# Two pre-norm transformer layers in one launch: instruction orders laid anew, with 45 steps of idle identity products on TensorE

### Which function is being tuned?

```python
x = x + L0_attn(layernorm(x))          # 16 heads of 8, rotary                       (chain s1)
x = x + L0_xattn(layernorm(x), ctx)    # 16 heads, 4 key heads, rotary               (chain s2)
x = x + L0_ffn(layernorm(x))           # 8 binary trees of depth 7, silu, one path   (chain s3)
x = x + L1_attn(layernorm(x))          # 16 heads, each row keeps its 32 top scores  (chains s4, x, g, s4t)
x = x + L1_xattn(layernorm(x), ctx)    # tanh-entangled query, one head of 128       (chain e)
x = x + L1_ffn(layernorm(x))           # 8 dense causal heads of 64 (d) + 8 heads on 32 routed tokens (r, m)

def top_k_attention(q, k, v):          # the costliest: 8 x 16 units of 256x256 scores
    scores = einsum('bhqd,bhkd->bhqk', q, k) / sqrt(8)
    topv, topi = top_k(scores, 32)
    return einsum('bhqk,bhkd->bhqd', softmax(sparse(topv, topi)), v)
```

### What was edited?

A new stream `w` with one kind of step, `heat`, is put into TensorE's order alone (the character `t`), 45 times. A heat step multiplies the 128x128 bf16 identity by itself eight times into the bank that the next user of the ring is to get, after a wait for that bank's last user; nothing reads the products, no semaphore is raised, and the bank is not counted as used. The strings of all five engines are also replaced by others: the same steps, each chain's own in the same sequence, but interleaved otherwise between chains (VectorE's new string first differs in its second character, TensorE's in its fourth). Of the 45 heat steps, 14 stand among the first 83 of TensorE's 1577 steps, 19 between there and step 832, and 12 behind.

```diff
 RING = 3
+HEAT = 8
...
-         "m": [("pick", 0), ("xg", 0), ("g", 0), ("p", 0), ("p", 1), ("rT", 0), ("s", 0), ("t", 0), ("o", 0), ("avT", 0), ("z", 0), ("y", 0)]}
+         "m": [("pick", 0), ("xg", 0), ("g", 0), ("p", 0), ("p", 1), ("rT", 0), ("s", 0), ("t", 0), ("o", 0), ("avT", 0), ("z", 0), ("y", 0)],
+         "w": [("heat", 0)]}
 ORDERS = {
...
-    "dve": ("!$$$$$$$$!!%#######%%%#%%%&&&&&&&&&&&&&&&%%%%%%%%%%%%%%%%&!/12&&&&&&&44444444&&&&&&&&&6666666666666666/12!&&&&&&&&&&&&&>&&&@ACD"
...
+    "dve": ("!%$$$$$$$$######!#!%%%%%%%%%%%%%%%%#%%%%%&&&&&&&&&&&&&&%&&/12&&&!44444&&&&44&&&&&4&&&&6666666666666666/12&&&&&&&&&&&&>&&&&@ACDC"
...
-    "pe": ("#$(#$&&&&&&&&&&&&&&&&7*,,,,,-,,,,-,,,.-,,,,-...(01#&&3&&&&&4&&&&&&&&&$*,,,,,-,6,666,666-6,6,66,66,666-.,,9,,..-;;;;.<;;;;=0<1;;="
...
+    "pe": ("#$(tt#$tt&&&&&&&&&&&&&&&&t7*t,t,,,t-,,,,.-,,,,.,-,,,.(-.t01#ttt&&3&&4&&&&&&&&&&&&&tt*$,,,,666-666,66,66,66,666-6,,,,..9-,,,,.;;;;"
...
 def banks_of(c, kind, i):
 
-    if c in ("x", "g"):
+    if c in ("x", "g", "w"):
         return []
...
 def share_banks(order):
 
-    place, previous, last = {}, {}, [None] * RING
+    place, previous, last, ahead = {}, {}, [None] * RING, {}
     for c, b, kind, i in order:
+        if c == "w":
+            ahead[b] = len(place) % RING, last[len(place) % RING]
         for use in ([("fold", 0)] if (c, b, kind) == ("e", 0, "xT") else []) + banks_of(c, kind, i):
             at = len(place) % RING
             place[c, b, use], previous[c, b, use], last[at] = at, last[at], (c, b, use)
-    return place, previous
+    return place, previous, ahead
...
-    place, previous = share_banks(order_of("pe"))
+    place, previous, unused = share_banks(order_of("pe"))
...
+                def heat(c, b, kind, i):
+                    at, ahead = unused[b]
+                    if ahead:
+                        pe.wait_ge(*freed(*ahead))
+                    if b == 0:
+                        pe.wait_ge(ready["identb_made"], 1)
+                    for i in range(HEAT):
+                        pe.matmul(ring[at][:, 0, 0:P], identb[:], identb[:], start=True, stop=True)
+
-                run("pe", {"s1": attn, "s2": attn, "s3": tree, "s4": prep, "s4t": tail, "e": entangled, "r": route, "d": dense, "m": sparse,
+                run("pe", {"w": heat, "s1": attn, "s2": attn, "s3": tree, "s4": prep, "s4t": tail, "e": entangled, "r": route, "d": dense, "m": sparse,
                      "x": search, "g": gather})
```

More of the change, by code:

```diff
@@ L129 @@
 ORDERS = {
[L130 to L162, removed]
@@ new lines @@
+    "sp": ("!!!!!!!!%%%2+%%%55+5:%%%2+2555K:KK%%%2555+:%%%+KKK%%2%555+:K2KK%%%555+:KKK2555:%%%+K2KKV555:VKKK5V55:KKKVVKKKVVssVssssss"),
+    "pool": ("!$%%%!$%)%%!/246666666666666666555)$%8%%!/26666666666666666>)A45EEE55EEEEEHKK8K/$26666666666666666QQQ%QQQQ%%Q4QQQQ>5R55)R!R8QQQQ"
+             "AQQQQQQQRR$/EE%EEEQRQQQQEEQQE%%RQQQQRQQ26666666666666666QQQQ)RQQQQHQQQRQ>RQQQKRQQQQQ!KQQQQRRQQQQ$RQQQQ%AQQQQR/%%RQQQQEE4E5QQQQ5E"
+             "EKR!)ERR5QQQ8QMQQQQEERQQQQRQQQQ26666666666666666QQRRQQRQQQQQQQQ/HRQ>RQQQQQKRQQRKQQQQAQQQQR4QQQQR$%QQ%Q%5EQE55QQQREEQERK)E2REE8QQ"
+             "QQ6666666666666666QQQQRQQQQRQQMRQQRQQQQQRQQQ>RQQQQQQQQRHQRQQQQQQQ!QRQQQ/RRKQQQQRQQQQKQQRQQK4QQQQ555RRQQQQQQQQAMR$8%QQ%EEEEQQRQQQ"
+             "QREEQQEERQQ2%666666666)QQQR6666666QQQQQRQQQQR>QQHRQQQQQQRQQQQR/QQQQKRQQQQKRQQQQARRQQQQ45QQQQRQQQEEERQ55EQQQQEREEEQQQQV2866666666"
+             "66666666RKRQQQMXQQQQQRQQQQRQQQQRQQQQVR>QQQQRQQQQHRRQQQKQQQQQRK^QQQQRRQQQQAQQQQXRcRQQQQ4RQQ5KeQQcQQQQRVEE5eQQQcREE5EEEEQRQQQQQQQR"
+             "QMHeRQQQQ8cQQQQR^eKQRQQQQQQQKKRQQQQXRcQQQQReQQQQR>cQQQQReQQQQcRRQQQQecVQQQReQQQQQ^QQQQXRRcQQQQRecQQQQMRecQQQQAecQQQQRRRQQQ^EEQEE"
+             "QQQEQREeQQEQERQVXQQQQQQQQaRcRHQQQQRRQQQQKceKKQiQQQRecQQQQRVecQQiQQmRQQReQQ^QQQMQRXQQQQRcQQQRQecQQQQRecRQQQVXQeQQQQcRmQQQQRe^QQQQ"
+             "RQQQQiaRQQQQcRQQRmcQQeQQQQReQQQQcRiRQQQQec^emRciaMecVeXcecm^eicmiecacemeciem"),
@@ new lines @@
+    "dve": ("!%$$$$$$$$######!#!%%%%%%%%%%%%%%%%%#%%%%%&&&&&&&&&&&&&&%&&/12&&&!44444&&&&44&&&&&4&&&&6666666666666666/12&&&&&&&&&&&&>&&&&@ACDC"
+             "CCCCCGH6666666666666666!/12QQCQQQQQQQQ&>&&&&&&&&&&&&&&&QQ@6666666666666666AQQQQQQQQ!QQQCQD/CCCCQQQCCCQ1Q2QQQQQQ&Q&&&&&&&&&&&G&&&"
+             "&HQQQQQQQQQQ>QQQQQQQQQQQQQ@QQQQQQQA!QQQQQ/QCQDQQCCCCCCCQQ&M&&&&&&&&1&&&Q&&&QQ&6666666666666666QQQ2QQQQQQ!QQQQQGQQQQHQQQQQQQ/QQQQ"
+             ">QQQQQQ@QAQQ1OQQQQQCQQDQQQQQCQCCCCCC2QQ&&Q&&&&&&&&&&&&&&QQ6666666666666666QQQQQQQQQQQQQGQMHQQQQQQQQQQ>QQQQQQQQQQQQQQQQ@Q/QQQQQQQ"
+             "QQQQQQQQQQAQQQQOQ1QQQ6666666666QMQ266666C6QDQCCCCCCCQQQQQQQ&&&&&&&&&&&&&&&Q&QQQQGQQQQQQQQQ>HQQQ@QQAQQQQOQQQQ/QQQQQQQ1QQQV2QQQQQQ"
+             "QQCQQDQCCCCCCQQQQCQQQQ6666666666666QQ66V6GMHQQQQQQQZQQQQQQQQQQQQ]QQ>QQQQQQQ^Q@QQOQVAQQQQQQQQQQQQQQQcQQZQQQdQeQQcQC]Q^QDdQCecQQQC"
+             "CCCCCQQQQQQQGQQHdQMQce66666666666Q66666QQQQdQVeQQQQQQQQQQcQQQQQQQdQeQ>cQQQQZdQQecQQhQQQdQ@e]^cQQQOAdQQQeQQQQQQQQcQZQhQdQecMQ]QQd"
+             "^ceQQQVQdQeQcQCQOQQdDeQQCCCCCCQQQQQQQQQQQQGCQQQHcVQQQdQQQQecQQQZahQQidQceQQQQQd]Qei^cQQQQdQQeZQQQMnQQpQQQcQQ]QhdOQe^cQQQVdQecQQs"
+             "QQdQeQQcQQQQdQeiQnQQpQQZQQQQsQQcQQQQ]Qd^cQQienQhQQdpQeQcQQQdQecasdQeQQciMdehcOVnidcepasdZec]^dnepicsdecnhpdcesadeincpdsenphs"),
@@ new lines @@
+    "act": ("$4C#%%%#($%%*7,,,%,-,,,,.-,,,,.,-,,,.-(.0#355*$,,,,%-,,,,%-%,,,,..9-,,,,.;;;;-<.;;;;0<;;;;==<;5;;;=<=3?(*#4,,,,B,-7,5DC55CCCCCCC"
+             ",,-,,,,IJKK.-,,,K,9.-L..$;;;0;<;;;;%;<;=;;3%%QQQQ<;;R;;4==7(<=5QQQ55Q?QQQQRS*R,,,,QS-#,,,,,,QQQ-,,..RBS-QQQQ,,$.,,RS9-QQQQ.RDC%T"
+             "CCCS0%C%CCCSQQQQRQ;;;Q;QQR(<QQQQ;;;;SU=R<;;*QQQS;;Q3R<;;;==;QQQQ<SI=,,,,RTQQQJUS?Q-KR,Q,,SQQ,Q-,R,,K,QQQS7#Q.RQQQQ$TS-.RU,%QQQQ,"
+             "%S,R%,QQSQQ.BK-.SRQQQQTURQQQ4QDCCCC5055SCCCQQQQSRRC*L(S,,QQQ,,,9Q-R.,,QQQQS#,-,RTQQQS,,,;Q;S;QQ-.RQQ;<;;;,NU.;QQR<,,,S=;;;QQ=R;-"
+             "QQQ.<;;S;;=QTQR<(=SQQQ0RI3QQQQU?JRKS7KQQQSQRSQTQQQKSU4RBQQQQR$5SQQQQ%%SDCR55QQQCCCQCSRQQQQCCC*RTU39SQQQQ,,,,;LR,-,,%;QQQQS;;R<Q;"
+             "S;;QQQ,;SQQ<=;R=;;;;<QQT;R;S;-NQQ<=Q=QRQQQ,,S,QR.UQ,?SQQQRQSQQQR,T,-UQ.,S.I,QQQRJQQQQ-K.S#QRQQQSSRK7TQQQQ0RSQQQQR4SUQQQQS5K5QQQQ"
+             "RRSTQQQ(U5QRLQQQQSB$%9R%SDC%CCC;;;QQQQ;RCSCCQQQQRQQS<;;;;<QQR;;;;QQQT=*S=<;QR;;;,SQQQ,QR,=<=QQQQ,SU-,?CS,,,QQQN-.R,.,,,3ITQR,-QQ"
+             "QQ,,S,JR-..QQQQ4URSKQQQQKKSSQQQQ07RSQQQQTRRQQUQQSB5RQQQQSRSDCC55LCCQQQQRTCUCCQQQQSSQQQQRW9XRY;;;;CQQQ<;;S;QRZQSQQ;[=QQQQTRQS;3<;"
+             ";;QQQRSQU<=;;;QQQ;RQS<==QQQQSR?NTRW7USQQQQRSQQQQIJKRKSQQQQSRQQQQRXYQKQQQ_SRcBTSQQQQSURZ4SdQQQQRc[5L5fQQQQRQQQQgT5dSDCcRQCCQQSQCC"
+             "CCCURSfQQQQQQQQRdgScRQQQSQTS9IfURd`;QQQQWJ;;;KR<;;;;KKSgf_=QQQQQQQQ<;gRSc;;;RTXYSQQ<;;QQ;=SR;QQQQ=Ud<R=SNcQQQQSfRQQQQZdTcRg[fQQQ"
+             "QSg?RdQQQQS`cUfgRdSWSQQQQQQQQXRYTf_gRcQQQQZS[URdSQQQQLcRfQQQQSdcgfNgSQQQQRdTcBfRSQQQQdRgSDCCCCUCQQQQQQRS`QQSCCRQQQTQSfR_g`aWQQQQ"
+             "cQQQQSRSdXYURcQIQQQRJQQQSKQZS[KKfbgRdcQQQQjkfRQQQQTgSdllcWSfRQQQQUXYdgRSQQZTmUfnQQoRg_SqNSQQQQR[QQcQQ`LSRdQQQcSfQTRrQQQQdcgURfQQ"
+             "QdjkllScgWQQRQQQfSRdgmSXnQQQQoYqRrSQQQQZf_QQQ`gaRQTjR[cSklQQQQUlRSQQQQdcSmSnoQQQQfTRdqRcSgQQQQrfRdSUcgfQQQQSdjgkllf_Rc`SbmTgaUdN"
+             "cfnjodcWqgrfXYdZc[kllgfjmdngobqf_r`ckllgdmcnofqadrcjgkllfdmbgncojqfrdkllgfmgnoqr"),
@@ new lines @@
+    "pe": ("#$(tt#$tt&&&&&&&&&&&&&&&&t7*t,t,,,t-,,,,.-,,,,.,-,,,.(-.t01#ttt&&3&4&&&&&&&&&&&&&tt*$,,,,666-666,66,66,66,666-6,,,,..9-,,,,.;;;;"
+             "-<.;;;;0<1;;;;==<;&&;&&;&&;&=&&<&&&=&3&&&?@(#*4,,,,,B-C7D,CCtCCFCFCCFFFF,FF,6-6666,,,,66I66J666666.-6,,,,.9-L..$;;;0;1<;;;;;tP<;"
+             "=;;3<;;PP;;4==(<7=&&&&&&&&&&&&&&&&S?t*@66666P6666666666P6,,,,S-#,,,,,,P-S,,..B-,,$.,C,S9-Dt.CCPCSTCFFP0C1CCFFSFF;FFPP;;;(S<;;&;;"
+             "&&&&&&&&&&&&&&U&=t<;;SP*;P;3T<;;;S=;=<I=,,,P,?SJU-SP,,,,,,-SP,,7P#@.S$T-,.SPU,,P,St.-BP.SCTUDS4PCCCCF0&F&&&&&&&&1&&&C&&&FFCC&SP6"
+             "666666666666666*L(S,,,,,SPP-9FF.,,,,#FS-T,,PF,S;;.;-PU;t<;;;,tN;.S<,,P,=;;;P;=-S.<;;;;T=SP(<=03PtSIJ?PU@7SSOP1TUS4BtCPDS$PPCCCSC"
+             "FF&&C&&&&&S&&&&F&&&&&CCF*S666666666F66P66666TtU39PF,,,,P;,L-SF,,;;;tt<S;;F,P;;PS<=;P=;;;;;<S;T;-N<Ut=,P,=S,,.SP?SPP,,-TU.,S.I,PJ"
+             "S-P.@7t#SSPTt0PSUtS4t1SPPLOPST(USP6666666666BP$66666C6SD9CCCC;FtF;;;CPFSCCF&&&&&F&&P&&&&&&S&&&S<T;;;;F<F;;F;;=*P=;P<;S;;,,,<=S,="
+             "U,-SPP?,,,@N-P.,.,,,3,IT-SOP,,,J-.U.S407SPSPP1STUSPBPCDSPSCCCFCFTLtCCCPSFFU66F6666666666666P6SFFFPWt9XY;;;;S<;;;ZPS;[P;=TS<3;;;S"
+             "PU<=;;;]SP;P<==SW?TNPU@S7IPOSPJSXYPS_PSTcBPSUZS4dS[PcCL]PTfSDPgdCPcSCCFFCCCCFFUFFFPFSfSdPPgtc6666666S6666666T66SUt9Ifd`;PWJS;;;P"
+             "<;;;;gf=_S<;PgPc;T;;SXYU;<;=;;SP=dP<NS=cSfTZdScgP[hPfU?gdS@]`cSPfPgOdWSXPPTYf_gcSZPhU[dScL]fSdPcSgPfNgdTcBCUfOdSDPgCSPCCCCFF`FSF"
+             "PPCStCFFFTPFSft_`gUWcSPtPdSXYcISJPZPS[ThtfbgdcjkSftPgd]llcWSfUPXYdgmSPZPTUfngSop_Nq[ScLP`P]ShdOScTPfrdScsgtUfPdPjkllcWgSfdgmSXnP"
```

(2 more changed lines are left out.)

### Where does the old version spend its time?

One profiled execution on the slowest core, in us unless ns is written; L12 is line 12 of the kernel. 1 busy time (PEld: TensorE's weight loads), 2 busy tenths in 40 slices (PEclk: granted clock), 3 DMA queues, 4 the chain that ended last, 5 costly groups with the idle time before them and its releaser, 6 DMA issues. The chain is left out here.

```text
span 1421.2 us, 25210 instructions
## 1 busy us (share of the span) xinstructions
PE 1115.4 (78%) x7256; PEld 749.8 (53%) x7256; DVE 1140.0 (80%) x4070; ACT 810.0 (57%) x2063; POOL 796.3 (56%) x1542
## 2 busy tenths in 40 slices
PE   2468788987887777747876766788898889999997
PEld 1133354464554445434544545665677667767775
DVE  3624344999999999999999998989999999996331
ACT  0124455485756764754675565748667666665553
POOL 5213365565664584346446565765668775666642
PEclk7575887598877878767887877978999989899998
DMA  6021212110130030013003000000200000000000
GB/s 170 1 26 25 24 27 46 28 21 5 27 45 3 18 54 3 1 32 41 2 6 86 35 5 23 24 4 13 64 5 1 13 16 9 2 9 5 5 9 8
DMA packets 51752, 33.35 MB, mean 23 GB/s; under 512 B 6240, under 2 KB 50016, under 8 KB 51104
## 3 DMA queue, kind: packets, MB, share of 16 engines
q1 hardware_dynamic: 51616, 31.76, 11.1%
HBM read 11.42 MB, written 1.05 MB: 9 GB/s over the span
## 5 line engine op out<-in xcount | busy, mean ns | idle before, releaser
L1040 DVE MATCH_REPLACE8 f_rest<-f_m,f_rest 128x256 f32<-128x256 f32 x768 | 307.9, 408 | 0.0
L1037 DVE MAX8 f_m<-f_rest 128x8 f32<-128x256 f32 x768 | 284.0, 411 | 0.0
L771 POOL TENSOR_TENSOR f_prob<-f_prob,f_prest 128x512 f32<-128x512 f32 x128 | 163.3, 1276 | 118.2 <-ACT f_prest L1328 115.5
L843 DVE TENSOR_REDUCE f_s_nmax<-f_ring 128x2 f32<-128x512 f32 x256 | 158.0, 679 | 51.9 <-PE f_ring L1405 51.5
L1117 ACT ACTIVATE f_s_pt<-f_ring 128x512 f32<-128x512 f32 x256 | 140.9, 607 | 55.9 <-PE f_ring L1429 42.3
L1405 PE MATMUL f_ring<-f_s_ks,f_s_qs 72*128 72x256 bf16 x512 | 124.9, 365 | 34.3 <-DMA f_s_ks<-f_s_parts 16.2
L1328 ACT ACTIVATE f_prest<-f_rest,f_negmax 128x256 f32<-128x256 f32 x256 | 117.0, 512 | 42.8 <-DVE f_rest L1040 32.1
L1321 ACT ACTIVATE f_prob<-f_pS,f_negmax 128x256 f32<-128x256 f32 x256 | 108.2, 480 | 48.3 <-PE f_pT L1754 30.7
L1429 PE MATMUL f_ring<-f_s_qs,f_s_ks 99*128 99x256 bf16 x512 | 102.2, 319 | 35.4 <-DMA f_s_qs<-f_s_nT 13.6
L1754 PE MATMUL f_pT<-ident,f_prob 128*128 128x128 f32 x512 | 96.9, 322 | 36.6 <-POOL f_prob L771 29.6
L1037 DVE MAX8 f_m<-f_pS 128x8 f32<-128x256 f32 x256 | 96.1, 417 | 11.5 <-ACT f_prest L1328 8.1
(11 more groups left out here) (283 smaller groups left out, 2612.5 us busy)
## 6 DMA issues: line engine op xcount, KB each, us to landing
f_s_qs<-f_s_parts SPq DMA_DIRECT2D x96, 64.0 KB
f_s_ks<-f_s_parts SPq DMA_DIRECT2D x96, 64.0 KB
f_s_qs<-f_s_parts SPq DMA_DIRECT2D x96, 32.0 KB
f_s_ks<-f_s_parts SPq DMA_DIRECT2D x96, 32.0 KB
f_d_w<-in_dense_w SPq DMA_DIRECT2D x1, 1280.0 KB, 6.7
f_m_w<-in_mosa_w SPq DMA_DIRECT2D x1, 1280.0 KB, 7.1
f_s_w<-in_w SPq DMA_DIRECT2D x3, 384.0 KB, 4.7
f_win<-in_win SPq DMA_DIRECT2D x1, 1024.0 KB, 8.6
```

What stands on the lines that cost most here:

```text
L771: pool.tensor_tensor(prob[:, n % 2], prob[:, n % 2], prest[:], ALU.subtract).then_inc(unit["p_made"], 1)
L843: v.tensor_reduce(h.nmax[:, i, :], bank(c, b, "s", i)[:], AX_X, ALU.max, negate=True).then_inc(s["nmax_made"], 1)
L1037: v.max(m8[:, at, qt, rnd, :], src[:, qt, :]).then_inc(chain["topk"], 1)
L1040: ins = v.match_replace(rest[:, at, qt, :], m8[:, at, qt, rnd, :], src[:, qt, :], LOW)
```

### How fast was the old version?

| what | value |
|---|---|
| time, median of 3 runs (lowest, highest) | 1414.12 us (1404.73, 1423.93) |
| the profiled execution: time, span | 1423.12 us, 1421.2 us |
| mean granted TensorE clock | 0.819 of full speed |
| busy, TensorE (PE) | 1115.4 us, 78% |
| busy, VectorE (DVE) | 1140.0 us, 80% |
| busy, ScalarE (ACT) | 810.0 us, 57% |
| busy, GpSimd (POOL) | 796.3 us, 56% |
| 768 `MAX8` + 768 `MATCH_REPLACE8` from SBUF, 256 + 256 from PSUM | 307.9 + 284.0 + 96.1 + 103.9 us of DVE |

### Did it help?

The edit saved 1.5% of the run time.

The changed kernel takes 1394.48 us (median of 4 runs, 1391.89 to 1400.09) against 1416.20 us (4 runs, one more than in the table above, 1404.73 to 1423.93): a ratio of 0.985, 95% interval 0.982 to 0.988. That is 21.7 us, 1.5%. The mean granted clock of TensorE went from 0.819 to 0.848 in the two profiled executions.

The account below looks back on a forecast made before the run. Bounds: a latency chain up to about 210 us, then VectorE full, TensorE leading from 1250 us. A search start 8 us sooner plus 6 us from new orders made 14 us: 1400 us, range 1374 to 1426.

Parts of the forecast that it names:

- The heat can pay only at the start, where a faster clock shortens a chain in which TensorE has a large part: Up to about 210 us, TensorE at half clock: full clock everywhere saves up to 25 us, the early steps catch 12.
- The 8 us assigned to a sooner start by clock: Start of VectorE's search: about 8 us sooner, from 12 us caught by early heat less 4 given back; everything behind shifts.
- In the stage full of VectorE work the heat neither gains nor costs: Where VectorE is full (145 of 150 us), the other heat steps fall into TensorE's free time, neither gaining nor costing much.
- The new orders give 6 us, in the stage where VectorE is full: New orders trim VectorE's 3% idle while full, some 28 us over six windows, by 6 us.
- The price of the heat: On TensorE: 0.10 us per product, 0.8 us per step, up to twice that at half clock; 45 steps some 40 to 60 us.
- a rival with a large price (30 us): Heat delays scores or search transposes: 30 steps cost 1 us each, no clock won, 1444 us; over 2% slower: chance 0.08.

Follow-up runs that it names:

- old orders, one character moved: Kernel before, with VectorE's step that writes the first chain's ones and clears the second's stacks moved ahead of layer norm statistics: 1414.23 us, ratio 0.999.
- An order joined from two others: No heat; all engines on the orders of the kernel before up to the search's eighth unit, then the new orders: 1433.32 us, ratio 1.010.

### Why the forecast time held, and where its reasons did not

**The main cause.** The change put other instruction orders on all five engines and 45 heat steps (eight idle products each) into TensorE's order. It took the kernel from 1416.2 to 1394.5 us, and the 21.7 us have two sources of about equal size. The new orders gain 12 us, and their part ahead of the top-32 search suffices for that: with no heat and all new orders the kernel took 1403.8 us, and with the new orders only up to the search, and the old ones from there, 1405.8 us. The heat gains the other 9 us, by the activity of its products: with one product in each step instead of eight the time was 1403.5 us again. The clock goes with it, a median over the runs of 0.838 with no heat or with one product and of 0.853 with eight.

**How the orders gain.** In the old orders VectorE stood at layer norm statistics that waited 9.86 us for GpSimd, while memsets stood behind them whose last ScalarE's copy of v, and so TensorE's next products, waited for; that copy came at 50.4 us before and at 45.8 us with the new orders and no heat; and later seven score reductions of another sequence stood ahead of the first sequence's rotation, where the new orders have three. VectorE before, and with the new orders without heat:

```profile
97.64 4.47 DVE L843 TENSOR_REDUCE f_s_nmax<-f_ring 128x2 f32<-128x512 f32 x7 [7.35 <-PE f_ring L1405]
```

```profile
94.19 2.08 DVE L847 TENSOR_REDUCE f_s_nmax<-f_ring 128x2 f32<-128x512 f32 x3 [7.95 <-PE f_ring L1409]
```

The rotation began at 103.2 us before and at 97.8 us with the new orders; 3.5 of these 5.4 us are there when the reductions begin, and 2 are the shorter block of reductions. The search began at 233.6 or 235.9 us (two profiles) before and at 219.3 to 223.6 us in six kernels with the new start. The memsets alone, moved in the old orders, started the search at 225.0 us in the one trace, and there its last transpose came 11 us sooner too; but the median of 12 runs was 1414.2 us, a ratio of 0.999 (0.997 to 1.001). Why the new start brings 12 us in the median and the single edit none stays open; one trace of it may not stand for its 12 runs. That the reductions' place is the missing part was read from the traces, not tried alone.

**"The heat can pay only at the start, where a faster clock shortens a chain in which TensorE has a large part": wrong.** This was the step that failed. With only the first 14 heat steps the clock of the first 120 us rose from 0.66 to 0.72, and the kernel took 1410.1 us, no less than with no heat (1403.8). With only the other 31 it took 1398.7 us, and with all 45 it took 1394.5. The later steps are thus needed, while what the early ones add beside them (4 us) is not clear of the noise. Ahead of the search, up to 210 us, TensorE waits for GpSimd's norms, for ScalarE's copy of v and for the DMA that stacks the keys, and a faster clock ended those waits hardly sooner: 26.9, 9.8 and 9.3 us with all the heat, 27.4, 9.8 and 10.8 without. The 8 us assigned to a sooner start by clock were at most 2.5 us in the traces (the search at 221.1 us with heat, 223.6 without).

**"In the stage full of VectorE work the heat neither gains nor costs": wrong as far as the runs can tell.** The gain needs the 31 later steps, and all but one of these ran at 220 us or later in the changed kernel's trace, in that stage or behind it. VectorE, nearly full there, was not quite full: in the window from 420 to 620 us it was busy 188.2 us at a clock of 0.77 without heat, and 191.6 us at 0.83 with all of it, and of 10.5 us of waits for TensorE 6.2 were left. Two things stand against booking these 3 us as 3 of the 9. Over the 1000 us from 240 to 1240 VectorE did 953.6 us of work without heat and 958.3 with all of it, but 956.1 with one product in each step and 957.4 with no heat and the old orders behind the search's start. And in the profile with one product the whole search took 1058.7 us, as short as with eight (1057.7). So the path from the clock to fewer waits of VectorE is likely and not shown, and how the 9 us divide over the stages can't be read from single executions.

**"The new orders give 6 us, in the stage where VectorE is full": size and place wrong.** They gave 12, and the part of them ahead of the search gave 11.7 of that by itself.

**The price of the heat: somewhat too high.** A product was put at 0.10 us, and all the heat at 40 to 60 us of TensorE (45 steps of 0.8 to 1.6 us would be 36 to 72). In the trace 24 of them take 1.50 us at full clock, 0.06 each, and 16 take 1.89 us at half clock, 0.12 each:

```profile
85.14 1.50 PE L1788 MATMUL f_ring<-f_identb 128*128 128x128 bf16 x24
...
107.04 1.89 PE L1788 MATMUL f_ring<-f_identb 128*128 128x128 bf16 x16
```

The 360 are 32.7 us of TensorE. The Trainium skill, "TensorE: Matmul & The Clock Gate", section "Wait — 56ns, not 53.3ns?", gives 55.6 ns between starts of such products at 2.4 GHz and 106.7 at 1.2 GHz. The trace agrees: less the last product's own 219 and 289 ns, the two rows leave 55.7 ns for each of 23 starts and 106.7 for each of 15. The forecast that ill-placed steps would cost was a rival with a large price (30 us); in the old orders the same steps cost a small one, 1420.0 us against 1416.2.

**The sum.** 8 us for the heat at the start and 6 for the orders in the search made 14, from 1414 to 1400 us; measured were 9 for the heat, none of it without the later steps, and 12 for the orders, at the start, from 1416.2 to 1394.5. That the 8 and the 9 are close is luck, since they stand for different stages, and the 6 was half of what the orders gave. The time lay in the range because the range was wide: 26 us to either side, more than the whole change.

### What carries over to other kernels?

The place with the lowest clock is not by itself the place for idle products: with 14 heat steps there and none elsewhere nothing was gained. Ask where another engine waits for TensorE's products and for nothing else; an engine that stands at 95% leaves the rest as such waits, and a faster clock may buy part of them. Heat belongs to the order that it was placed for: the same 45 steps gained 9 us in one and lost 4 in the other. Where every engine works down a fixed list, look first for a step that waits while steps that others need stand behind it, and judge the edit by medians of many runs: the one edit whose trace started the search 9 to 11 us sooner was worth 1.6 us in the medians (1415.8 to 1414.2), which can't be told from nothing. An order joined from two others can cost by itself (here 16 us), so a splice that loses says little on its parts.

### What did the runs show of the hardware?

The last stage of this kernel has two lengths, and the same kernel shows both. From the last search transpose to the end, with the granted clock of the last 120 us:

| kernel | us | clock |
|---|---|---|
| before, first profile | 124.9 | 0.91 |
| before, second profile | 119.9 | 0.97 |
| changed | 118.7 | 0.97 |
| new orders, no heat | 118.8 | 0.97 |
| new orders, first 14 heat steps | 118.8 | 0.96 |
| new orders, other 31 heat steps | 118.9 | 0.96 |
| new orders, one product in each heat step | 124.6 | 0.89 |
| old orders, heat | 126.2 | 0.89 |
| old orders, one character moved | 124.8 | 0.92 |
| new orders up to the search, old ones behind, no heat | 124.1 | 0.92 |
| old orders into the search, new ones behind, no heat | 119.0 | 0.96 |

Five to six microseconds hang on whether TensorE, busy 106 to 109 of these 120 us in every row, is granted 0.89 to 0.92 or 0.96 to 0.97 of full speed. What decides it is not shown. The first two rows are the same kernel; but with the new orders at the end five of six profiles have the short stage and with the old ones one of five, so the orders may shift the odds. It is one part of the spread of a per cent between runs of the same kernel (1404.7 to 1423.9 us before), and a reason not to read 5 us from two single traces.
